# Layer 0 of a two-layer block: two dense PSUM banks, joined value products in each fourth slot, front copies one slot later

## What was changed

The bank that only received the turned results (`ps_t`) is given up: the turn goes back into `ps_y`, and the turned maxima go into `ps_r`. The feed-forward part gets two banks in turn (`ps_f`, 2 x 512). The three calls of `values` become one, in each fourth slot, and the dense work is placed in the three other slots of four. In a slot, `dense` now comes right after the third unit of `key_scores` and ahead of the third unit of `max_scores`, where before it came last. On ScalarE the third exponential of a slot comes after the copies of the front, and those copies are made one slot later. The buffer `xnT` gets a fourth place, and the loop has two slots less at its end.

```diff
--- before.py
+++ after.py
@@ -199,11 +199,11 @@
     with ctx:
         HEADS = B * H0 // REP * REP
         STEPS = HEADS // HKV
-        LAG, END = 12, HEADS + 12 + 5
+        LAG, END = 12, HEADS + 12 + 3
         EARLY, OWN = TPB + 1, TPB
         FFN0 = 1
         HALF = T // 2
-        NQ, NV, NX = 3, 3, 3
+        NQ, NV, NX = 3, 3, 4
         STEPS_R, NS_ = 7, NP_ * 2 + 2
         KEYS_BY_SP, FOLDED = 1, 6
         RQ = MROW + NP_
@@ -262,12 +262,12 @@
         ps_s = psum(ctx, nc, "a_ps_s", [P, 2, 512])
         ps_e = psum(ctx, nc, "a_ps_e", [P, 2, 512])
         ps_y = psum(ctx, nc, "a_ps_y", [P, 512])
-        ps_t = psum(ctx, nc, "a_ps_t", [P, TPB, P])
-        ps_f = psum(ctx, nc, "a_ps_f", [P, 512])
+        ps_f = psum(ctx, nc, "a_ps_f", [P, 2, 512])
         ps_r = psum(ctx, nc, "a_ps_r", [P, 512])
+        ps_t = ps_y[:, :].rearrange("p (a c) -> p a c", c=P)
+        ps_m = ps_r[0:HKV * TPB, 0:P]
         ps_parts = ps_r[:, :].bitcast(BF16).rearrange("p (m c) -> p m c", c=P)
-        ps_lag = ps_e[:, 1, :]
-        ps_h = (ps_f[:, :], ps_t[:, :, :].rearrange("p a c -> p (a c)"))
+        ps_h = (ps_f[:, 0, :], ps_f[:, 1, :])
 
         (id_in, const_in, mask_in, ones_in, late_in, had_in, wgu_in, wd_in, wqkv_in, scale_in, dve_step, pool_step,
          had_ready, had_copied, down_had, down_copied, w_ready, v_clear, var_ready, std_ready, rstd_ready,
@@ -299,11 +299,11 @@
         def ffn_at(s):
 
             n, c = divmod(s - FFN0, 16)
-            return (n, c) if 0 <= n < 2 * B and c < 12 else (None, None)
-
-        def dense_bank(n, i):
-
-            return ps_lag if n == 0 and i % 2 else ps_f
+            return (n, c // 4 * 3 + c % 4) if 0 <= n < 2 * B and c % 4 < 3 else (None, None)
+
+        def dense_bank(i):
+
+            return ps_f[:, i % 2, :]
 
         def front_at(s, c):
 
@@ -588,13 +588,20 @@
 
                     act.wait_ge(h_ready, n * NI0 + i - 1)
                 if n == 0:
-                    nc.scalar.activation(th[:, i % 2, :], dense_bank(n, i)[:, 0:HALF], ACT.Silu,
+                    nc.scalar.activation(th[:, i % 2, :], dense_bank(i)[:, 0:HALF], ACT.Silu,
                                          scale=ws_ug[:, 1, i:i + 1]).then_inc(th_ready, 1)
                     if i == NI0 - 1:
                         nc.scalar.activation(warm[:, :], ident[:, 0:1], ACT.Exp)
                     return
-                nc.scalar.activation(th[:, i % 2, :], dense_bank(n, i)[:, 0:HALF], ACT.Tanh,
+                nc.scalar.activation(th[:, i % 2, :], dense_bank(i)[:, 0:HALF], ACT.Tanh,
                                      scale=half_g[:, i:i + 1]).then_inc(th_ready, 1)
+
+            def exponential(i, u):
+                act.wait_ge(st_ready, i * 3 + u + 1)
+                w = UCOL[u + 1] - UCOL[u]
+                nc.scalar.activation(probs[:, i % HKV, UCOL[u]:UCOL[u + 1]],
+                                     ps_e[:, (i * 3 + u) % 2, 0:w],
+                                     ACT.Exp, scale=SCALE0).then_inc(exp_done, 1)
 
             act.wait_ge(half_ready, 1)
             nc.scalar.activation(warm[:, :], ident[:, 0:1], ACT.Silu)
@@ -602,7 +609,7 @@
                 n, c = ffn_at(s - 1)
                 if n is not None and c < NI0:
                     tanh(n, c)
-                y = group_at(s, 3)
+                y = group_at(s, 1)
                 if y is not None:
                     act.wait_ge(pv_done, y + 1)
                     if y:
@@ -617,21 +624,19 @@
                     elif i == 0:
 
                         act.wait_ge(w_ready, 2)
-                    for u in range(3):
-                        act.wait_ge(st_ready, i * 3 + u + 1)
-                        w = UCOL[u + 1] - UCOL[u]
-                        nc.scalar.activation(probs[:, i % HKV, UCOL[u]:UCOL[u + 1]],
-                                             ps_e[:, (i * 3 + u) % 2, 0:w],
-                                             ACT.Exp, scale=SCALE0).then_inc(exp_done, 1)
-                f = front_at(s, 1)
+                    exponential(i, 0)
+                    exponential(i, 1)
+                f = front_at(s - 1, 1)
                 if f is not None:
                     copy_xT(f)
-                f = parts_at(s)
+                f = parts_at(s - 1)
                 if f is not None:
                     copy_parts(f)
-                f = front_at(s, 3)
+                f = front_at(s - 1, 3)
                 if f is not None:
                     copy_qkv(f)
+                if 0 <= i < HEADS:
+                    exponential(i, 2)
 
         @block.vector
         def _(dve):
...
...
...
@@ -755,7 +760,7 @@
                     if n:
 
                         dve.wait_ge(m_split, n * NP_)
-                    V.tensor_scalar(negmaxT[:, :], ps_t[0:HKV * TPB, 0, :], -1.0, None, ALU.mult)\
+                    V.tensor_scalar(negmaxT[:, :], ps_m, -1.0, None, ALU.mult)\
                      .then_inc(neg_ready, 1)
                 if s < HEADS:
                     max_unit(s, 0)
...
@@ -812,6 +818,9 @@
                 if f >= TPB:
 
                     pe.wait_ge(xT_copied, min(f + 2, NT))
+                if f >= EARLY:
+
+                    pe.wait_ge(neg_ready, f - EARLY + 1)
                 if f:
                     pe.wait_ge(staged, f)
                 for m in range(NS_):
...
@@ -899,63 +907,49 @@
                                            start=False, stop=True, skip_group_check=True)
                 ins.then_inc(st_ready, 1)
 
-            def values(y, u):
+            def values(y):
                 n, G = divmod(y, 2)
                 b = n // REP
-                if u == 0:
-                    if y:
-                        pe.wait_ge(y_copied, y)
-                pe.wait_ge(exp_done, (4 * y + 3) * 3 + u + 1)
-                for a, c in UNITS[u]:
-                    for j in range(4):
-                        ins = nc.tensor.matmul(
-                            ps_y[VW * j:VW * (j + 1), a * P:T],
-                            v_pad[:, b % NV * TPB + a, 4 * G + j, :],
-                            probs[:, 4 * G + j, UCOL[u] + c:UCOL[u] + c + T - a * P],
-                            start=(a == 0), stop=(u == 2), skip_group_check=True)
-                if u == 2:
-                    ins.then_inc(pv_done, 1)
+                if y:
+                    pe.wait_ge(norm_done, y)
+                pe.wait_ge(exp_done, (4 * y + 4) * 3)
+                for u in range(3):
+                    for a, c in UNITS[u]:
+                        for j in range(4):
+                            ins = nc.tensor.matmul(
+                                ps_y[VW * j:VW * (j + 1), a * P:T],
+                                v_pad[:, b % NV * TPB + a, 4 * G + j, :],
+                                probs[:, 4 * G + j, UCOL[u] + c:UCOL[u] + c + T - a * P],
+                                start=(a == 0), stop=(u == 2), skip_group_check=True)
+                ins.then_inc(pv_done, 1)
 
             def transpose_y(y):
                 pe.wait_ge(y_copied, y + 1)
-                if y:
-                    pe.wait_ge(norm_done, y)
-
-                n = (LAG + 4 * y + 7) // HKV - 1
-                pe.wait_ge(neg_ready, min(n + 1, STEPS))
                 for a in range(TPB):
                     ins = nc.tensor.transpose(ps_t[:, a, :], y_raw[:, a * P:(a + 1) * P], ident[:, :])
                 ins.then_inc(yT_ready, 1)
 
             def transpose_max(n):
                 pe.wait_ge(max_done, (n + 1) * HKV * 3)
-                if n == 0:
-                    pe.wait_ge(had_copied, 8)
-
-                y = (HKV * (n + 1) - LAG - 7 + 3) // 4
-                if y > 0:
-                    pe.wait_ge(norm_done, min(y, 2 * STEPS))
+                pe.wait_ge(qkv_copied, min(n + EARLY + 1, NT) * 2)
+                pe.wait_ge(staged, min(n + EARLY, NT))
                 if n:
                     pe.wait_ge(neg_ready, n)
-                nc.tensor.transpose(ps_t[0:HKV * TPB, 0, :],
+                nc.tensor.transpose(ps_m,
                                     headmax[:, n % 2].rearrange("p g a -> p (g a)"),
                                     ident[:, :]).then_inc(mT_ready, 1)
 
             def gate_up(n, i):
-                if n:
-                    pe.wait_ge(h_ready, n * NI0 + i)
-                elif i >= 2:
-                    pe.wait_ge(h_ready, i - 1)
-                elif i:
-                    pe.wait_ge(qkv_copied, EARLY * 2)
+                if i >= 2:
+                    pe.wait_ge(h_ready, n * NI0 + i - 1)
+                elif n:
+                    pe.wait_ge(added, n * 2 - 1 + i)
                 else:
                     pe.wait_ge(had_copied, 8)
-                if n and i == 0:
-                    pe.wait_ge(added, n * 2)
                 pe.wait_ge(xT_copied, n * 2 + 2)
                 for w in range(2):
                     for k in range(KD):
-                        ins = nc.tensor.matmul(dense_bank(n, i)[:, w * HALF:(w + 1) * HALF],
```

(33 more changed lines are left out.)

## The computation

```python
B, T, D, H, HKV, HD, INTER = 4, 512, 256, 32, 8, 8, 1024
xn = layernorm(x)
q, k, v = (xn @ wq.T, xn @ wk.T, xn @ wv.T)      # heads of width 8, rotary on q and k
attn = softmax(q @ k.T / sqrt(HD) + causal_mask)  # 4 * 32 heads of 512 x 512
y = attn @ v
h = fwht(xn * SU_ug) / SCALE
h = silu(h @ W_gate.T * s_gate) * (h @ W_up.T * s_up)
f = (fwht(h * SU_dp) / SCALE) @ W_down.T * s_down
x = x + y @ wo.T + f
# layer 1: attention over the batch, and a mixture of 64 experts, 8 for each token
```

## Baseline

| | before |
|---|---|
| device time, median of 3 runs | 1123.4 us (1119.95 to 1126.49) |
| span of the profiled execution | 1126.1 us |
| TensorE busy in the span | 1073.2 us (95%) |
| VectorE busy | 703.5 us (62%) |
| ScalarE busy | 656.2 us (58%) |
| TensorE busy from 200 to 280 us (layer 0) | 79.70 of 80 us |
| VectorE, ScalarE busy from 200 to 280 us | 50.77 us, 42.17 us |
| granted TensorE clock from 80 to 520 us | 1.00 |

### Its profile

The page is one execution under the profiler, slowest core; times in us unless marked ns, Lnnn a source line. Parts: engine busy times, 40 slices in busy tenths (PEclk is TensorE's granted clock), DMA queues, the critical chain, the costliest instruction groups (busy, mean ns, idle before and its releaser), DMA issues. The chain is left out here.

```text
span 1126.1 us, 25117 instructions
## 1 busy us (share of the span) xinstructions
PE 1073.2 (95%) x7605; PEld 662.0 (59%) x7606; DVE 703.5 (62%) x2445; ACT 656.2 (58%) x1339; POOL 451.0 (40%) x521
## 2 busy tenths in 40 slices
PE   6889999999999999999889889999999999999998
PEld 3466666666666656564665545555555555555566
DVE  6876666566665666762349846566566656565668
ACT  4325554545555444547444757777877787777741
POOL 4234032223122000000220057777777777777620
PEclk9899999999999999999989979999999999999999
DMA  7501030113111211102111567484657645578387
GB/s 248 113 11 33 12 64 11 33 31 54 33 32 32 44 33 23 23 2 58 38 44 32 148 141 245 149 265 138 191 173 224 206 142 182 179 230 280 105 309 294
DMA packets 81789, 129.66 MB, mean 115 GB/s; under 512 B 32884, under 2 KB 53109, under 8 KB 81142
## 3 DMA queue, kind: packets, MB, share of 16 engines
q1 hardware_dynamic: 61852, 77.13, 24.3%
q0 software_dynamic: 15360, 47.21, 13.2%
q10 hardware_dynamic: 4448, 3.72, 1.1%
HBM read 97.57 MB, written 30.05 MB: 113 GB/s over the span
## 5 line engine op out<-in xcount | busy, mean ns | idle before, releaser
L710 DVE CUSTOM_DVE_ANT_0 a_masked<-a_ps_s,a_mask 128x512 bf16<-128x512 f32 (+3 forms) x512 | 230.3, 487 | 161.5 <-PE a_ps_s L877 159.3
L623 ACT ACTIVATE a_probs<-a_ps_e 128x512 f32<-128x512 f32 (+1 forms) x384 | 187.9, 526 | 119.9 <-PE a_ps_e L898 118.6
L1930 PE MATMUL e_ps_gu<-e_w_gu,e_xT 128*64 x640 | 208.8, 470 | 2.2 <-ACT e_s_gu L1745 1.6
L1930 PE MATMUL e_ps_gu<-e_s_gu,e_xT 128*64 128x352 f32 x640 | 208.8, 470 | 0.0
L188 POOL DMA_INDIRECT yn<-rows,inv x160 | 159.2, 995 | 121.2 <-DVE inv L1456 61.8
L1706 POOL DMA_INDIRECT y<-e_y,dst x160 | 164.5, 1028 | 58.5 <-issue 28.0
L1955 PE MATMUL e_ps_y<-e_w_d,e_hT 88*64 x640 | 151.5, 379 | 0.9 <-DVE e_hT L1822 0.9
L1955 PE MATMUL e_ps_y<-e_s_d,e_hT 88*64 88x256 f32 x640 | 151.5, 379 | 0.0
L895 PE MATMUL a_ps_e<-a_qT,a_kT 75*128 75x512 bf16 (+3 forms) x512 | 140.8, 303 | 2.1 <-ACT a_probs L623 1.6
L877 PE MATMUL a_ps_s<-a_kT,a_qT 72*128 72x512 bf16 (+3 forms) x512 | 132.3, 302 | 4.5 <-DVE a_headmax L710 2.6
L1930 PEld LDWEIGHTS e_ps_gu<-e_w_gu,e_xT 128*64 128x64 f32 x640 | 81.7, 137 | 91.7 <-issue 89.1
(11 more groups left out here) (259 smaller groups left out, 1880.1 us busy)
## 6 DMA issues: line engine op xcount, KB each, us to landing
e_w_gu<-e_gu SPq DMA_DIRECT2D x64, 352.0 KB
e_w_d<-e_down SPq DMA_DIRECT2D x64, 176.0 KB
a_qT<-qk_parts SPq DMA_DIRECT2D x45, 192.0 KB
e_w_gu<-y SPq DMA_DIRECT2D x8, 768.0 KB
qk_parts<-a_stage SPq DMA_DIRECT2D x16, 256.0 KB, 2.6
qkv<-y SPq DMA_DIRECT2D x12, 256.0 KB
e_w_d<-y SPq DMA_DIRECT2D x4, 768.0 KB
yn<-rows,inv POOLq DMA_INDIRECT x160
```

Of the source, the lines that this page charges most:

```text
L623: nc.scalar.activation(probs[:, i % HKV, UCOL[u]:UCOL[u + 1]], ps_e[:, (i * 3 + u) % 2, 0:w], ACT.Exp, scale=SCALE0).then_inc(exp_done, 1)
L710: ins = V.tensor_tensor_reduce(masked[:, n % 2, c:c + w], ps_s[:, n % 2, c:c + w], mask[:, T - w:T], 1.0, -3e38, ALU.add, ALU.max, headmax ...
L1930: ins = nc.tensor.matmul(ps_gu[r * SEG:(r + 1) * SEG, j % 2, 0:2 * INTER1], xT[:, j // 2 % 2, j % 2, k * P + r * SEG:k * P + (r + 1) * SEG ...
```

## Expected

The prediction took TensorE to bound layer 0, busy 79.70 of 80 us. It summed 26 us lost and 17 gained, took somewhat less for the waits as they may overlap others, and expected 1129 us, range 1114 to 1141 us.

## On the chip

Run time went up by 0.58%.

The changed kernel takes 1130.9 us (median of 20 runs, 1127.6 to 1137.0) and the kernel before, run beside it, 1123.2 us (1119.7 to 1129.2). The ratio is 1.0058, with a 95% interval from 1.0045 to 1.0071. The change makes the kernel slower by about 0.6%.

What follows compares the result with a forecast made beforehand.

Steps and rivals of the forecast that it cites:

- TensorE's waits decide: Layer 0: TensorE was busy 79.70 of 80 us, so only TensorE time or waits of TensorE count.
- The first down product waits for the last gate: Once a round, TensorE arrives at 1.3 us, VectorE ends about 2.3 us into the slot: 1 us lost, 8 us over 8 rounds.
- Joining the value products gains: Value products of a group take 2.36 us at once, 2.78 us in parts: 0.42 us for 31 groups, about 13 us gained.
- ScalarE's copy and exponential hold up the third unit of key scores: Slot after the values: about 0.45 us of wait; two other dense slots: perhaps 0.1 us; 17 to 19 us over 29 fours.
- Short waits of the slots without dense work go: Slots of layer 0 that had no dense work: a few short waits go, some 2 us gained over the layer.
- The end of the layer may give back 1 us: End of layer 0, with whole slots of scores only: may give back 1 us.
- The start of the layer may give back 1 us: Start of layer 0: may give back 1 us, as the end may.

## Review

### Why the prediction came out right, and which of its steps did not

The forecast was a slower kernel, at 1129 us, and it took 1130.9 us against 1123.2 us. The total was right. Four steps of the forecast held; three did not, and their errors partly cancelled, so that the total came this near is in part luck: by the estimates below the second dense bank gave some 8 us more than forecast, and the end of the layer took some 8 us more.

The main cause of the slower time is that the new order makes TensorE wait in three separate places, which together cost more than the joined value products and the second dense bank bring; at the third of them, the end of the layer, most of the cost is the lower clock that goes with the waits. With all three removed the kernel took 1115.0 us, 0.992 of the time of the kernel before; with them it took 1130.9 us, 1.0058 of it. Alone, the wait of the first down product for the last gate gave back 7.5 us (1123.4 us with that product waiting for seven gates), the copy ahead of the first exponential 6.2 us (1124.8 us with the two exchanged), and the joined products in the last 12 slots 5.6 us (1125.4 us with the last four groups in parts). By the ratios to the kernel before, each run beside it, these are 4.8, 3.9 and 2.7 us. None of them alone makes the loss, and each left out brings the kernel nearer to the time of before. What the other parts of the change do, the second bank, the place of the dense work and the later copies of the front, no run measures one by one.

**TensorE's waits decide.** This held. Its queue is taken in order, and each edit that shortened a wait of it shortened the kernel. In the slots themselves the gain was the wait: the seven slots that had waited for the last gate became 0.98 to 0.99 us shorter each, and all other slots up to 128 but two (slots 32 and 96) kept their length.

**The first down product waits for the last gate: 1 us in each of 8 rounds, 8 us.** This held: 0.98 us in each of seven rounds and 0.9 us of wait in the first. By the ratios the time fell by 4.8 us without it, by the medians by 7.5 us; in the profile of that run a wait for a load took part of the gain back.

**Joining the value products gains 0.42 us in each of 31 groups, 13 us.** As a term of the sum this held: with the same products entered three times in one slot, that slot grew by 0.47 to 0.48 us. Net it is less, as the slot behind shrank by 0.21 us, and the time rose by 6.9 us only, to 1137.8 us; the forecast had that wait as a term of its own. The Trainium skill says in "TensorEngine Tiling (Array Packing)", under Key Properties, that changing the tiling mode makes TensorE drain. The runs fit that, as two entries more into products on 32 output rows cost 0.47 to 0.48 us; that it is a drain, no run here shows.

**ScalarE's copy and exponential hold up the third unit of key scores: 0.45 us in each fourth slot and 0.1 us in the two other dense slots, 17 to 19 us.** This held. Read from start to start, TensorE could have gone on at 207.62 us and went on at 208.03 us, 0.41 us later; in a slot with the turn of a later tile it was 0.33 us (221.96 to 222.29 us), and in the two other dense slots 0.13 us (211.60 to 211.73 us). With about 28 slots of the first kind and 56 of the second that is near 18 us. The exchange of the copy and the first exponential removed 0.2 to 0.3 us of it in each slot behind the values, 7.2 us up to slot 128; the rest is the bare way from the first key scores over the exponential to the third, and stays.

**Short waits of the slots without dense work go: 2 us.** This step failed in place and in size. The waits that the second dense bank removes stood in the slots with dense work. There a gate and up piece could not start before VectorE's gate had read the piece ahead, and a slot with one behind another lasted at least 4.13 us: with the value products joined and nothing else of the change made, slots with nothing but scores and such a piece still took 4.13 us, and the kernel took 1151.7 us, 2.7% more than the one before. In the kernel before, a part of the value products stood inside that wait. Its size: in the kernel before the weight loads of the gate and up products stood idle 6.8 us for the gate, in 18 waits; in the kernel after none is listed. The rows of these weight loads, before and after (how many, busy us, mean ns, idle us before them and what ended most of it):

```profile
L958 PEld LDWEIGHTS a_ps_f<-a_xnT,a_w_gu 128*128 128x128 f32 x480 | 87.8, 192 | 18.2 <-DVE a_hT L740 6.8
L952 PEld LDWEIGHTS a_ps_f<-a_xnT,a_w_gu 128*128 128x128 f32 x512 | 94.5, 195 | 12.1 <-issue 0.3
```

The sum of slots 12 to 128 gives a little more. Joining takes off 28 times 0.47 us, 13 us; the waits for ScalarE add 18 us, seven waits of 0.98 us for the last gate 7 us, and two more dense pieces of 1.73 us 3.5 us, together 15 us more, where the profile has 4.6 us more. That leaves some 10 us for what the second bank and the shorter waits gave, an estimate from those rows. The forecast missed it because it read TensorE as full, from 79.70 us busy of 80. The modelled end of a product lies 0.16 us behind the moment at which the next can start (0.38 us against 0.22 us for 512 columns), so that much of each wait shows as busy, and a wait of 0.38 us in the weight loads was hardly to be seen in that number. In the Trainium skill, "Perfetto Trace Analysis" says under Identifying the Most-Contended Engine that the busy share of matmuls isn't a good measure of how close a kernel is to its limit, because they are pipelined. This trace agrees as far as it goes: by that row the kernel before had 0.30 us of idle time in 80 us.

**The end of the layer may give back 1 us.** This step failed. From slot 128 to layer 1 the kernel took 36.23 us where it had taken 28.94. The forecast saw short slots of scores only and not what they are paced by: ScalarE, with three exponentials a slot. In the old order the parts of the values filled TensorE's waits for it; joined, they stop TensorE's scores for 2.3 us, ScalarE runs dry, and in the three other slots TensorE waits, 4.6 us in the list where there had been 1.6. With the last four groups in parts again the stretch took 30.42 us. The lower granted clock belongs to the same stretch: its mean was 0.86 against 1.00 before and 1.00 with the parts back. It is the larger part of the loss: four slots took 10.38 us at a clock of 0.83, and the same four, also with joined products, took 8.77 us at the full clock in the kernel whose first down product waits for seven gates, and 8.35 us with the parts back, so the waits alone are 0.4 us of it. The forecast had no term for the clock.

**The start of the layer may give back 1 us.** This step left a cost out. Slot 12 began 1.1 us earlier, but it begins between 78.2 and 82.4 us in the eight profiles, whose mean granted clock from 42 to 78 us lies between 0.86 and 1.00, so that isn't shown to come from the change. Against it, two dense pieces that ran in the first twelve slots now run in the part where TensorE has no room, and 2 times 1.73 us stand there. The forecast did not count them.

The wait before slot 96, for the load of the last batch (2.0 to 2.4 us, and 3.9 to 4.1 us in the length of that slot), was in the two kernels that had the down wait removed, and was shorter or absent in the others. The edit has a part in it. The three transfers that the wait is for start 10.2 us ahead of slot 96 in the changed kernel, and 9.2 us (the down wait removed) and 8.9 us (all three edits) ahead of it in these two, as slot 91, in which the chain that leads to them begins, is 0.98 us shorter and ScalarE's order is changed in the second. In the six kernels that waited there, TensorE went on 10.7 to 12.0 us after that start. So about 1 us of the wait comes with the edits; the rest is how long the transfers took, and why that varies is open. Of the 3.9 to 4.1 us in the length of the slot, 0.8 and 1.7 us are the value products behind the wait, at 3.19 and 4.05 us in place of 2.36.

### What to carry to other kernels

Before a piece of work is moved, ask what wait it stands in: value products that looked like a cost in three slots were partly the filler of a round trip over another engine, and joining them alone cost 2.7%. When TensorE's queue is the path, every reordering needs each wait read again at its new place, with the time at which its releaser is done and the time at which TensorE now arrives; here three small edits at such places turned 0.6% slower into 0.8% faster. The last slots of a pipeline have another limit than its middle, and a schedule made for the middle should be checked against them.

### What the runs showed of the hardware that was not expected

- Entering and leaving a run of side-by-side products on 32 output rows costs about 0.24 us of TensorE each time: two more entries for the same products made a slot longer by 0.47 to 0.48 us.
- A lower clock can come with short waits. In the changed kernel TensorE had waited four times behind slot 128, 0.24 to 0.47 us each, when a group of value products ran 3.41 us in place of 2.36 us, at a mean granted clock of 0.68; two more ran 3.3 and 3.5 us, after waits of at most 0.7 us. With the same waits the first of these groups still ran at the full clock in the kernel whose down product waits for seven gates. All five kernels with joined products in that stretch had a mean clock of 0.86 to 0.90 there, the three with parts 1.00. One longer wait did the same: behind 2.38 us of waiting for a load a group took 3.19 us, behind 2.00 us in another kernel 4.05 us.
- A TensorE that shows 79.70 us busy in 80 can still stand at waits of 0.3 to 0.4 us several times a round, as 0.16 us of each is covered by the modelled end of the product ahead. They show in the idle time of the weight loads.
